# GpSimd waits for a landing ahead of every seventh gather, and TensorE gathers 17 of a turn's 52 tiles

## The chip, the cores and the metric

The kernel runs on one core of one Trainium2 chip. The metric is the device time of one execution in microseconds (us). All inputs lie in HBM at the start and the result is back in HBM at the end. Five engines work beside each other: TensorE (PE in the profile, PEld for its weight loads), VectorE (DVE), ScalarE (ACT), GpSimd (POOL) and SyncE (SP), which here only issues transfers. They are tied together by counting semaphores alone.

## The reference

A layer of a graph network: the node features are normalised, each edge takes the features of its source node, adds its own, and the sum over a node's edges goes through two dense layers.

```python
h = jnp.maximum(_layernorm(x, axis=-1), 0.0)        # 6250 nodes x 64
msg = jax.nn.relu(h[src] + edge_attr)               # 206250 edges x 64
agg = jax.ops.segment_sum(msg, dst, num_segments=h.shape[0])
h = h + agg
h = jax.nn.relu(h @ W1 + b1)
x = x + h @ W2 + b2
```

The edges are sorted by `dst`; `src` is random. The gather `h[src]` is what the kernel spends its time on.

## The kernel before

The edges are cut into 124 chunks of 13 tiles of 128 edges. Four chunks make a turn; chunk `(t, u)` is the `u`-th of turn `t`, and there are 31 turns. Turn 0 and the turns 28 to 30 (`EARLY_TURNS`) are written out, turns 1 to 27 are a hardware loop on every engine.

Each chunk's 13 rows of source features come by two ways. GpSimd gathers most tiles with an indirect DMA a tile (`gather_rows`, L360), from the table `h_table` in HBM. The other tiles are TensorE's: `PE_TILES` says how many in each chunk of a turn, (4, 4, 4, 4) before. For such a tile ScalarE and VectorE compare the keys of its edges with the block numbers and write a one-hot matrix (`compare_keys`, L635, L639 and L728, into one of two `keyhot` buffers). TensorE then multiplies it with the table, held in SBUF as a high and a low half, in 14 matmuls of 448 columns (`candidates`, L1084), into one of four PSUM banks `ps_cand`. A column block holds 7 candidate nodes; VectorE masks them (L843, `picked`) and reduces (L849) into the chunk's `gath`.

When all 13 tiles of chunk c are there, VectorE adds the edge features (`sum_edges`, L879), applies the relu and splits off the first and last node of each partition (L889, two instructions), and reduces (L899). These three steps of chunk c stand between the picks of chunk c + 1. TensorE scatters the two ends of each partition into a window of the node sums (`scatter_chunk`, L383), for two chunks at a time in the loop, behind the candidate tiles of the second of two chunks. VectorE adds the window to `agg` (L920). The parts of the dense layers that are complete are woven into the last turns.

The order on GpSimd is the program's. Ahead of a chunk it waits for its indices and for the sum of the chunk four before, whose `gath` it overwrites. Within a chunk some gathers wait for a candidate count:

```python
gather_rows(u, n, gathered[u], {i * n // m: pe_before(old_t, old_u, i) + 1 for i in range(m)})
```

This ties gather `i * n // m` of chunk c to tile i of chunk c - 2: `cands_ready` is raised by the last matmul of each of TensorE's tiles. GpSimd can therefore not run more than two chunks ahead of TensorE. VectorE's picks wait for the same semaphore, and so do the comparisons of the chunk after next. TensorE, for its part, waits for `masked` (a pick is done) before it overwrites a bank. SP reloads the index pair of two chunks once all their gathers have landed, the keys (from `key_table`) once both chunks' comparisons are done and the edge features (832 KB for two chunks) once they are summed.

Of the kernel before, what the change touches and what calls it, by code (L numbers as in the profile page):

```python
# [29 lines left out]
SLOTS = 4  # L30
# [39 lines left out]
EARLY_TURNS = range(28, TURNS)  # L70
# [2 lines left out]

PE_TILES = (4, 4, 4, 4)
PE_FIRST = (3, 4, 4, 4)
PE_LAST = ((4, 4, 4, 4), (3, 4, 3, 4), (3, 3, 2, 2))
PE_MAX = max(PE_TILES)
PE_TURN = sum(PE_TILES)  # L80

assert PE_FIRST[-1] == PE_TILES[-1] and PE_MAX == max(*PE_FIRST, *PE_LAST[0], *PE_LAST[1], *PE_LAST[2])
CAND = GROUP
KEY_BLOCKS = N_GROUPS
DVE_BLOCKS = 2
CAND_BANKS = 4
F16 = mybir.dt.float16
BF16 = mybir.dt.bfloat16
# [14 lines left out]
def pool_tiles(t, u):  # L103
    return TILES_PER_CHUNK - pe_tiles(t, u)


def pe_before(t, u, i=0):

    if isinstance(t, int):
        return sum(pe_tiles(c // SLOTS, c % SLOTS) for c in range(t * SLOTS + u)) + i  # L110
    return t * PE_TURN + (sum(PE_FIRST) - PE_TURN + sum(PE_TILES[:u]) + i)

# [7 lines left out]

def cand_bank(t, u, i):
    if isinstance(t, int) and t == 0:
        return (sum(PE_FIRST[:u]) + i + PE_TURN - sum(PE_FIRST)) % CAND_BANKS
    if isinstance(t, int) and t in EARLY_TURNS:
        return (pe_before(t, u, i) - pe_before(EARLY_TURNS[0], 0)) % CAND_BANKS
    return (sum(PE_TILES[:u]) + i) % CAND_BANKS


def bank_uses_before(t, u, i):

    if isinstance(t, int):
        used = [pe_before(k // SLOTS, k % SLOTS, j) + 1 for k in range(t * SLOTS + u + 1)
                for j in range(pe_tiles(k // SLOTS, k % SLOTS))
                if (k < t * SLOTS + u or j < i) and cand_bank(k // SLOTS, k % SLOTS, j) == cand_bank(t, u, i)]
        return used[-1] if used else None
    place = sum(PE_TILES[:u]) + i
    same = [q for q in range(place) if q % CAND_BANKS == place % CAND_BANKS]
    if same:  # L140
        return pe_before(t, 0, same[-1] + 1)
    return pe_before(t, 0, [q for q in range(PE_TURN) if q % CAND_BANKS == place % CAND_BANKS][-1] + 1 - PE_TURN)

# [21 lines left out]
def build(nc, x_rows, x_cols, src_t, src_keys, src_cands, dst_t, base_t, edges_t, w1, b1, w2, b2, out):  # L167
# [8 lines left out]
    with ExitStack() as ctx:  # L176
# [174 lines left out]
        again_out = sem("again_out")  # L351
        again_stored = sem("again_stored")

        def gather_rows(u, tiles, signal, released=None):

            for r in range(tiles):
                if released is not None and r in released:
                    nc.gpsimd.wait_ge(cands_ready, released[r])
                    nc.gpsimd.sem_inc(slot_taken, 1)
                nc.gpsimd.indirect_dma_start(  # L360
                    out=gath[u][:, r, :], out_offset=None, in_=h_table,
                    in_offset=bass.IndirectOffsetOnAxis(ap=idx[u][:, r:r + 1], axis=0),
                ).then_inc(signal, 16)
# [5 lines left out]
        def back(t, u, n):  # L369

            turns = (n - u + SLOTS - 1) // SLOTS
            return t - turns, u - n + turns * SLOTS
# [151 lines left out]
        @block.gpsimd  # L524
        def _(pool):
            nc.gpsimd.iota(iota_i[:, :], [[1, P]], base=0, channel_multiplier=0).then_inc(iota_made, 1)
            nc.gpsimd.iota(iota_p[:, :], [[0, 1]], base=0, channel_multiplier=1).then_inc(iota_made, 1)

            nc.gpsimd.iota(key_iota_i[:, :], [[P, KEY_BLOCKS]], base=0, channel_multiplier=1).then_inc(iota_made, 1)

            for g in range(N_GROUPS):
                pool.wait_ge(mean_ready, g + 1)
                centre(nc.gpsimd, g).then_inc(centred, 1)

            pool.wait_ge(h_stored, 16 * N_GROUPS)
            for u in range(SLOTS):
                pool.wait_ge(idx_loaded[u // PAIR], 16)
                gather_rows(u, pool_tiles(0, u), gathered[u])  # L540

            def gather_chunk(t, u):
                pool.wait_ge(idx_loaded[u // PAIR], t * 16 + 16)

                pool.wait_ge(summed, t * SLOTS + (u + 1 - SLOTS))

                old_t, old_u = back(t, u, 2)
                n, m = pool_tiles(t, u), pe_tiles(old_t, old_u)
                gather_rows(u, n, gathered[u], {i * n // m: pe_before(old_t, old_u, i) + 1 for i in range(m)})

            with pool.Fori(1, EARLY_TURNS[0]) as t:
                for u in range(SLOTS):
                    gather_chunk(t, u)
            for t in EARLY_TURNS:
                for u in range(SLOTS):
                    gather_chunk(t, u)

            pool.wait_ge(flag_ready, 1)
            flag = pool.value_load(outside_i[0:1, 0:1], min_val=0, max_val=P)
            with pool.If(flag > 0):  # L560
                with pool.Fori(0, N_CHUNKS) as c:
                    pool.wait_ge(g_free, c + 1)
                    pool.wait_ge(g_idx_loaded, c * 16 + 16)
                    pool.sem_inc(slot_taken, 1)
                    gather_rows(0, TILES_PER_CHUNK, g_gathered)
# [649 lines left out]
```

## Time and profile before

| | |
|---|---|
| median of 3 runs | 1792.23 us (1790.06 to 1795.24) |
| the profiled execution's own time | 1790.18 us |
| its span, first to last instruction | 1788.4 us |
| TensorE busy, share of the span | 1493.7 us, 84% |
| VectorE busy | 1298.7 us, 73% |
| ScalarE busy | 792.9 us, 44% |
| GpSimd busy | 1108.8 us, 62%, 1125 gathers |
| mean granted TensorE clock | 0.925 of 2.4 GHz |

All five views come from one execution. Matmuls overlap, so their durations add up to more than the busy time, and the pace is to be read from their starts. GpSimd's busy time of a gather is the making of its descriptors, not the transfer. "Issue" as a releaser stands for time in which nothing that the profile shows was waited for, "remote" for a semaphore update whose maker the profile does not name.

### The profile page before, as it was taken

The numbers are of one execution on the slowest core, as the hardware profiler recorded it, in microseconds if no ns is written. First come the engines' busy times: TensorE is split into PE (matmuls) and PEld (weight loads), VectorE is DVE, ScalarE is ACT, GpSimd is POOL, SyncE is SP. The second block draws the span as 40 slices with busy tenths as digits, with TensorE's granted clock in tenths as the row PEclk, the third lists the DMA queues.
The fourth block names the chain that finished last, engine by engine and source line by source line (L and its number), as shares of the span: only waits on it lengthen the run. The fifth ranks groups of instructions, "written<-read, shape, count | busy, mean of one in ns | idle before, by whom it ended". The sixth has DMA issues, their size and how long they took to land.

```text
span 1788.4 us, 25018 instructions
## 1 busy us (share of the span) xinstructions
PE 1493.7 (84%) x7491; PEld 724.3 (41%) x7491; DVE 1298.7 (73%) x2068; ACT 792.9 (44%) x883; POOL 1108.8 (62%) x1139
## 2 busy tenths in 40 slices
PE   5687888898988888888888888889888888889675
PEld 2243444343444444444434443444444444444232
DVE  8576777776777777777767777777677677779466
ACT  5244445444544454444444444444454445444221
POOL 5776666565666566666666666666566656668661
PEclk9789999898999998999989999999999999999796
DMA  4312222122122121221222212212212222122120
GB/s 165 93 45 73 56 61 72 46 73 71 47 72 65 53 72 49 70 72 47 72 65 54 72 49 69 71 47 73 72 47 72 63 55 72 47 72 73 46 58 22
DMA packets 67305, 115.14 MB, mean 64 GB/s; under 512 B 29826, under 2 KB 32898, under 8 KB 67282
## 3 DMA queue, kind: packets, MB, share of 16 engines
q1 hardware_dynamic: 30274, 75.86, 13.1%
q0 software_dynamic: 36000, 36.94, 10.4%
q10 hardware_dynamic: 1008, 2.06, 0.3%
q8 instruction: 11, 0.18, 0.0%
q14 instruction: 12, 0.10, 0.0%
HBM read 111.43 MB, written 3.34 MB: 64 GB/s over the span
## 4 chain that ended last, share of the span: by engine, by line
PE 69%; issue 14%; DVE 11%; another core or an unknown queue 4%; POOL 1%; DVEq 1%; DMA 1%; ACT 0%; SPq 0%; ACTq 0%
PE ps_cand L1084 66%; DVE parts L889 3%; DVE gath L849 2%; DVE picked L843 2%; PE ps L383 1%; POOL gath L360 1%; DVE ends L899 1%; PE ps_edge L412 1%; DVE keyhot L728 0%; DVEq L910 0%; PE ps_edge L427 0%; DVE xh L879 0%; DMA xh<-x_rows 0%; DMA h_table<-xh 0%
## 5 line engine op out<-in xcount | busy, mean ns | idle before, releaser
L360 POOL DMA_INDIRECT gath<-h_table,idx_pair x1125 | 1101.4, 979 | 636.1 <-issue 322.2
L1084 PE MATMUL ps_cand<-table_hi,keyhot 128*128 128x448 f16 x3388 | 1244.4, 367 | 106.9 <-issue 105.3
L1084 PE MATMUL ps_cand<-table_lo,keyhot 128*128 128x448 f16 x3388 | 1243.3, 367 | 95.2 <-issue 94.5
L843 DVE TENSOR_TENSOR picked<-ps_cand,cand_mask 128x448 f32<-128x448 f32 x487 | 300.5, 617 | 407.8 <-remote 304.2
L1084 PEld LDWEIGHTS ps_cand<-table_hi,keyhot 128*128 128x128 f16 x3388 | 341.3, 101 | 470.3 <-issue 192.9
L1084 PEld LDWEIGHTS ps_cand<-table_lo,keyhot 128*128 128x128 f16 x3388 | 341.2, 101 | 456.0 <-issue 184.7
L635 ACT ACTIVATE keyhot<-key_pair,key_bias 128x512 f16<-128x512 f16 (+2 forms) x600 | 375.3, 701 | 232.1 <-remote 124.1
L626 ACT ACTIVATE ps_edge<-edge_pair 128x832 f32<-128x832 f32 x108 | 93.7, 868 | 609.6 <-DVE parts L889 340.7
L849 DVE TENSOR_REDUCE gath<-picked 128x64 f32<-128x448 f32 x487 | 297.8, 612 | 4.1
L639 ACT ACTIVATE keyhot<-keyhot,hot_bias 128x2560 f16<-128x2560 f16 (+2 forms) x120 | 287.2, 2393 | 3.9
L899 DVE TENSOR_REDUCE ends<-parts 128x128 f32<-128x1664 f32 x124 | 232.5, 1875 | 0.0
L889 DVE SCALAR_TENSOR_TENSOR parts<-ps_edge,side 128x832 f32<-128x832 f32 x216 | 210.2, 1014 | 10.3 <-issue 10.3
L879 DVE TENSOR_TENSOR ps_edge<-gath,ps_edge 128x832 f32<-128x832 f32 x108 | 109.9, 1018 | 0.0
L728 DVE TENSOR_SCALAR keyhot<-key_pair,key_iota 128x512 f16<-128x512 f16 (+2 forms) x268 | 86.2, 366 | 1.2 <-DMA key_pair<-key_table 0.7
L383 PE MATMUL ps<-onehot,ends 128*64 128x64 f32 x496 | 38.4, 248 | 30.8 <-issue 29.7
L920 DVE TENSOR_TENSOR agg<-agg,ps 128x64 f32 x124 | 27.1, 219 | 50.0 <-DVE agg L920 24.2
L418 ACT ACTIVATE xh<-ps_edge,b_sb 64x448 f32<-64x448 f32 (+2 forms) x14 | 8.8, 629 | 109.2 <-PE ps_edge L412 109.1
L412 PE MATMUL ps_edge<-agg,w_sb 128*64 128x448 f32 (+2 forms) x28 | 19.4, 792 | 37.8 <-DVE x_sq L437 15.8
L383 PEld LDWEIGHTS ps<-onehot,ends 128*64 128x64 f32 x496 | 25.7, 147 | 62.1 <-issue 61.0
L889 DVE SCALAR_TENSOR_TENSOR parts<-xh,side 128x832 f32<-128x832 f32 x32 | 49.5, 1588 | 0.0
L861 DVE TENSOR_TENSOR onehot<-iota_f,place 128x128 f32<-128x128 f32 x124 | 35.0, 282 | 2.7 <-remote 2.7
L412 PEld LDWEIGHTS ps_edge<-agg,w_sb 128*64 128x64 f32 x28 | 3.6, 176 | 43.1 <-DVE x_sq L437 18.8
(77 smaller groups left out, 165.4 us busy)
## 6 DMA issues: line engine op xcount, KB each, us to landing
edge_pair<-edges_t SPq DMA_DIRECT2D x62, 832.0 KB
gath<-h_table,idx_pair POOLq DMA_INDIRECT x1125
key_pair<-key_table SPq DMA_DIRECT2D x62, 256.0 KB
h_table<-xh SPq DMA_DIRECT2D x7, 224.0 KB, 4.0
out<-x_sq SPq DMA_DIRECT2D x6, 224.0 KB
idx_pair<-src_t SPq DMA_DIRECT2D x62, 13.0 KB
xh<-x_rows ACTq DMA_DIRECT2D x4, 224.0 KB, 5.2
dst_i<-dst_t ACTq DMA_DIRECT2D x1, 806.0 KB, 7.7
```

The costliest lines, as they stand in the source:

```text
L360: nc.gpsimd.indirect_dma_start(out=gath[u][:, r, :], out_offset=None, in_=h_table, in_offset=bass.IndirectOffsetOnAxis(ap=idx[u][:, r:r + ...
L383: last = nc.tensor.matmul(bank[k * D:(k + 1) * D, 0:WIN], ends[u][:, k, :], onehot[u][:, k, :], start=True, stop=True)
L626: nc.scalar.activation(edge_near, edge[u], ACT.Copy).then_inc(edge_copied, 1)
L635: last = nc.scalar.activation(keyhot[u % 2][:, a, 0:n], key[u][:, P * PE_MAX - n:], ACT.Abs, bias=key_bias[:, a:a + 1])
L639: nc.scalar.activation(keyhot[u % 2][:, DVE_BLOCKS:, 0:n], keyhot[u % 2][:, DVE_BLOCKS:, 0:n], ACT.Relu, bias=hot_bias[:, 0:1], scale=-1.0 ...
L728: last = nc.vector.tensor_scalar(keyhot[u % 2][:, a, 0:n], key[u][:, P * PE_MAX - n:], key_iota[:, a:a + 1], 1.0 / SCALE, ALU.is_equal, AL ...
L843: nc.vector.tensor_tensor(picked[i][:, :, :], ps_cand[buf][:, 0:D * CAND].rearrange("p (d b) -> p d b", b=CAND), mask.to_broadcast([P, D, ...
L849: nc.vector.tensor_reduce(gath[u][:, pool_tiles(t, u) + i, :], picked[i][:, :, :], AX_X, ALU.add).then_inc(selected, 1)
L879: nc.vector.tensor_tensor(edge_near if near(t) else edge_sum, gath[u][:, :, :], edge_near if near(t) else edge[u], ALU.add).then_inc(summe ...
L889: last = nc.vector.scalar_tensor_tensor(out=parts[:, k, :, :], in0=(edge_near if near(t) else edge_sum).rearrange("p r d -> p d r"), scala ...
L899: nc.vector.tensor_reduce(ends[u][:, :, :], parts[:, :, :, :], AX_X, ALU.add).then_inc(ends_ready, 1)
L1084: last = nc.tensor.matmul(bank[:, 0:D * CAND], keyhot[u % 2][:, a, i * P:(i + 1) * P], half[:, a, :, :].rearrange("p d b -> p (d b)"), sta ...
```

## The change

TensorE takes five tiles of the second chunk of a turn in the loop (17 of 52 tiles), so GpSimd gathers 35 instead of 36. `PE_MAX` becomes 5, and everything that is laid out by it grows: the keys of a chunk in `key_table` and `key_pair` (640 instead of 512), `keyhot`, `src_c`, `cand_mask`. The written-out turns keep their numbers of tiles. As 17 is no multiple of the four banks, `place_bank` gives the last place of a turn bank 2. And ahead of each gather whose number in the turn is a multiple of `REST_AFTER`, GpSimd waits until the gather before it has landed. In the loop these are the gathers 0, 7, 14, 21 and 28 of a turn; in the last three turns (116 gathers) the count runs on, which makes 17 rests.

```diff
-PE_TILES = (4, 4, 4, 4)
+PE_TILES = (4, 5, 4, 4)
...
+REST_AFTER = 7
...
+def place_bank(place):
+    whole = PE_TURN // CAND_BANKS * CAND_BANKS
+    return place % CAND_BANKS if place < whole else (place - whole + CAND_BANKS // 2) % CAND_BANKS
...
-    return (sum(PE_TILES[:u]) + i) % CAND_BANKS
+    return place_bank(sum(PE_TILES[:u]) + i)
...
+        def landed(t, u, r):
+
+            if r == 0:
+                t, u = back(t, u, 1)
+                r = pool_tiles(t, u)
+            if isinstance(t, int):
+                count = 16 * (pool_through(t, u) - pool_tiles(t, u) + r)
+            else:
+                count = t * (16 * pool_tiles(1, u)) + 16 * (pool_tiles(0, u) - pool_tiles(1, u) + r)
+            nc.gpsimd.wait_ge(gathered[u], count)
+
+        def rests(t, u):
+
+            if isinstance(t, int):
+                ahead = sum(pool_tiles(c // SLOTS, c % SLOTS) for c in range(EARLY_TURNS[0] * SLOTS, t * SLOTS + u))
+            else:
+                ahead = sum(pool_tiles(1, k) for k in range(u))
+            return [r for r in range(pool_tiles(t, u)) if (ahead + r) % REST_AFTER == 0]
+
+        def gather_rows(u, tiles, signal, released=None, resting=(), t=None):
 
             for r in range(tiles):
+                if r in resting:
+                    landed(t, u, r)
+                    if r not in released:
+                        nc.gpsimd.sem_inc(slot_taken, 1)
                 if released is not None and r in released:
                     nc.gpsimd.wait_ge(cands_ready, released[r])
                     nc.gpsimd.sem_inc(slot_taken, 1)
...
+                gather_rows(u, n, gathered[u], {i * n // m: pe_before(old_t, old_u, i) + 1 for i in range(m)},
+                            rests(t, u), t)
```

On GpSimd, the second chunk of a turn in the loop before: `gath1` is the chunk's buffer, `cands_ready` the count of TensorE's finished tiles.

```order
L358 REGISTER_ALU [waits summed]
L360 DMA gath1<-h_table,idx_pair0 128x64 [waits cands_ready]
L360 DMA gath1<-h_table,idx_pair0 128x64
L358 REGISTER_ALU
L360 DMA gath1<-h_table,idx_pair0 128x64 [waits cands_ready]
L360 DMA gath1<-h_table,idx_pair0 128x64
L358 REGISTER_ALU
L360 DMA gath1<-h_table,idx_pair0 128x64 [waits cands_ready]
L360 DMA gath1<-h_table,idx_pair0 128x64
L358 REGISTER_ALU
L360 DMA gath1<-h_table,idx_pair0 128x64 [waits cands_ready]
L360 DMA gath1<-h_table,idx_pair0 128x64 x2
```

The same chunk on GpSimd of the change (its L389 is L360 of before); `gathered1` counts the landings of this chunk's gathers.

```order
L387 REGISTER_ALU [waits summed]
L389 DMA gath1<-h_table,idx_pair0 128x64 [waits cands_ready]
L389 DMA gath1<-h_table,idx_pair0 128x64
L387 REGISTER_ALU
L389 DMA gath1<-h_table,idx_pair0 128x64 [waits cands_ready]
L389 DMA gath1<-h_table,idx_pair0 128x64
L387 REGISTER_ALU
L389 DMA gath1<-h_table,idx_pair0 128x64 [waits cands_ready]
L369 ISA
L389 DMA gath1<-h_table,idx_pair0 128x64 [waits gathered1]
L387 REGISTER_ALU
L389 DMA gath1<-h_table,idx_pair0 128x64 [waits cands_ready]
```

Eight gathers stand there instead of nine, and the sixth of them, the 14th of the turn counted from 0, now also waits for the landing of the fifth.

On VectorE, the picks of the last chunk of a turn in the loop of the change, with the sums of the chunk before between them; the number behind `ps_cand` is the bank.

```order
L873 TENSOR_TENSOR picked1<-ps_cand2,cand_mask 128x448
L919 ISA [waits ends_ready,summed]
L919 SCALAR_TENSOR_TENSOR parts<-ps_edge,side 128x832
L919 ISA
L919 SCALAR_TENSOR_TENSOR parts<-ps_edge,side 128x832
L879 TENSOR_REDUCE gath3<-picked1 128x64 [waits masked]
L872 REGISTER_ALU
L873 ISA [waits cands_ready]
L873 TENSOR_TENSOR picked2<-ps_cand3,cand_mask 128x448
L929 TENSOR_REDUCE ends2<-parts 128x128 [waits parted]
```

They go on, still on VectorE of the change, with the last pick of the turn:

```order
L879 TENSOR_REDUCE gath3<-picked2 128x64 [waits masked]
L872 REGISTER_ALU
L873 ISA [waits cands_ready]
L873 TENSOR_TENSOR picked3<-ps_cand2,cand_mask 128x448
L879 TENSOR_REDUCE gath3<-picked3 128x64 [waits masked]
```

The last pick reads bank 2 again, two tiles after the pick of `picked1`; before, the four picks of this chunk read banks 0, 1, 2 and 3.

## Rows read from the trace of the kernel before

**Rows 1.** The page, parts 1 and 4: busy time; chain that ended last

```profile
PE 1493.7 (84%) x7491; PEld 724.3 (41%) x7491; DVE 1298.7 (73%) x2068; ACT 792.9 (44%) x883; POOL 1108.8 (62%) x1139
PE 69%; issue 14%; DVE 11%; another core or an unknown queue 4%; POOL 1%; DVEq 1%; DMA 1%; ACT 0%; SPq 0%; ACTq 0%
```

**Rows 2.** Instructions that touch gath: count, duration min/median/max ns, first and last start

```profile
L360 POOL DMA_INDIRECT gath<-h_table,idx_pair x1125: 938/944/4195, 25.9 to 1749.5; - x188
...
L879 DVE TENSOR_TENSOR ps_edge<-gath,ps_edge x108: 1009/1019/1030, 123.6 to 1592.7; 128x832 f32<-128x832 f32 x108
L879 DVE TENSOR_TENSOR xh<-gath,edge_pair x16: 1002/1016/1067, 46.0 to 1771.3; 128x832 f32<-128x832 f32 x16
```

**Rows 3.** Timeline of GpSimd: start us, duration us, instruction, idle before

```profile
826.96 0.94 POOL L360 DMA_INDIRECT gath<-h_table,idx_pair  x1 [2.26 <-PE ps_cand L1084]
...
836.94 0.94 POOL L360 DMA_INDIRECT gath<-h_table,idx_pair  x1 [0.30 <-issue]
840.58 0.94 POOL L360 DMA_INDIRECT gath<-h_table,idx_pair  x1 [2.70 <-remote]
...
853.07 0.95 POOL L360 DMA_INDIRECT gath<-h_table,idx_pair  x1 [0.31 <-issue]
857.15 0.94 POOL L360 DMA_INDIRECT gath<-h_table,idx_pair  x1 [3.13 <-remote]
```

**Rows 4.** Chain of waits in order of time, 780 to 880 us: start, us

```profile
838.50 0.20 PE ps L383
838.70 1.09 issue
839.79 0.56 PE ps L383 x7
...
852.61 0.78 issue
...
853.73 1.77 issue
```

**Rows 5.** Timeline of VectorE, same stretch

```profile
839.96 0.62 DVE L843 TENSOR_TENSOR picked<-ps_cand,cand_mask 128x448 f32<-128x448 f32 x1 [3.72 <-PE ps_cand L1084]
...
856.52 0.62 DVE L843 TENSOR_TENSOR picked<-ps_cand,cand_mask 128x448 f32<-128x448 f32 x1 [1.56 <-remote]
```

**Rows 6.** Sums of waits: us in total, times, longest

```profile
DVE picked L843 <- remote: 304.2, 90, 17.0
...
POOL gath L360 <- remote: 181.8, 71, 5.4
...
POOL gath L360 <- PE ps_cand L1084: 119.2, 70, 4.2
```

**Rows 7.** Timeline of TensorE at either clock

```profile
799.80 0.35 PE L1084 MATMUL ps_cand<-table_lo,keyhot 128*128 128x448 f16 x1
799.99 0.35 PE L1084 MATMUL ps_cand<-table_hi,keyhot 128*128 128x448 f16 x1
...
816.09 0.58 PE L1084 MATMUL ps_cand<-table_hi,keyhot 128*128 128x448 f16 x1
816.46 0.58 PE L1084 MATMUL ps_cand<-table_lo,keyhot 128*128 128x448 f16 x1
```

**Rows 8.** Windows: us, busy of PE, PEld, DVE, ACT, POOL; clock, DMA share, GB/s

```profile
164.00:1592.00 1428.00, 1237.24 (x6241) 599.17 (x6241) 1044.60 (x1666) 671.76 (x730) 888.73 (x937) 0.94 0.23 63
1592.00:1788.00 196.00, 145.28 (x716) 71.83 (x714) 136.03 (x200) 55.59 (x74) 111.94 (x99) 0.84 0.20 53
```

**Rows 9.** Transfers of 781.77 to 785.77 us in 40 slices; timelines, 40 to 62 us

```profile
GB/s 0 0 0 20 164 123 21 0 0 0 0 0 0 0 0 0 102 164 41 21 0 0 0 0 0 0 0 0 0 0 0 0 0 0 0 0 0 0 0 0
...
43.48 0.94 POOL L360 DMA_INDIRECT gath<-h_table,idx_pair  x1 [0.30 <-issue]
...
46.00 1.04 DVE L879 TENSOR_TENSOR xh<-gath,edge_pair 128x832 f32<-128x832 f32 x1 [0.93 <-issue]
```

**Rows 10.** Timeline of VectorE near the end

```profile
1683.04 0.62 DVE L843 TENSOR_TENSOR picked<-ps_cand,cand_mask 128x448 f32<-128x448 f32 x1 [11.28 <-remote]
```

More of the change, by code:

```diff
@@ L80 @@
 PE_TURN = sum(PE_TILES)
-assert PE_FIRST[-1] == PE_TILES[-1] and PE_MAX == max(*PE_FIRST, *PE_LAST[0], *PE_LAST[1], *PE_LAST[2])
+assert PE_FIRST[-1] == PE_TILES[-1] and PE_MAX >= max(*PE_FIRST, *PE_LAST[0], *PE_LAST[1], *PE_LAST[2])
 CAND = GROUP
@@ L118, in pool_through @@
     return t * pool_tiles(1, u) + pool_tiles(0, u)
+def place_bank(place):
+    whole = PE_TURN // CAND_BANKS * CAND_BANKS
+    return place % CAND_BANKS if place < whole else (place - whole + CAND_BANKS // 2) % CAND_BANKS
 def cand_bank(t, u, i):
     if isinstance(t, int) and t == 0:
-        return (sum(PE_FIRST[:u]) + i + PE_TURN - sum(PE_FIRST)) % CAND_BANKS
+        return place_bank(sum(PE_FIRST[:u]) + i + PE_TURN - sum(PE_FIRST))
     if isinstance(t, int) and t in EARLY_TURNS:
         return (pe_before(t, u, i) - pe_before(EARLY_TURNS[0], 0)) % CAND_BANKS
-    return (sum(PE_TILES[:u]) + i) % CAND_BANKS
+    return place_bank(sum(PE_TILES[:u]) + i)
 def bank_uses_before(t, u, i):
@@ L138, in bank_uses_before @@
     place = sum(PE_TILES[:u]) + i
-    same = [q for q in range(place) if q % CAND_BANKS == place % CAND_BANKS]
+    same = [q for q in range(place) if place_bank(q) == place_bank(place)]
     if same:
         return pe_before(t, 0, same[-1] + 1)
-    return pe_before(t, 0, [q for q in range(PE_TURN) if q % CAND_BANKS == place % CAND_BANKS][-1] + 1 - PE_TURN)
+    return pe_before(t, 0, [q for q in range(PE_TURN) if place_bank(q) == place_bank(place)][-1] + 1 - PE_TURN)
 EARLY_AT = EARLY_CHUNK + 5
@@ L352, in build @@
         again_stored = sem("again_stored")
-        def gather_rows(u, tiles, signal, released=None):
+        def landed(t, u, r):
[14 more added lines that the diff above has]
+        def gather_rows(u, tiles, signal, released=None, resting=(), t=None):
             for r in range(tiles):
+                if r in resting:
+                    landed(t, u, r)
+                    if r not in released:
+                        nc.gpsimd.sem_inc(slot_taken, 1)
                 if released is not None and r in released:
@@ L548, in gather_chunk @@
                 n, m = pool_tiles(t, u), pe_tiles(old_t, old_u)
-                gather_rows(u, n, gathered[u], {i * n // m: pe_before(old_t, old_u, i) + 1 for i in range(m)})
+                gather_rows(u, n, gathered[u], {i * n // m: pe_before(old_t, old_u, i) + 1 for i in range(m)},
+                            rests(t, u), t)
             with pool.Fori(1, EARLY_TURNS[0]) as t:
```

## The prediction

> **What bounds the kernel now.** I read the page's first lines, then the two tile rows that give the pace, then one stretch of a few turns on three engines, then the sums of waits, and last the end of the program.
>
> The page says that TensorE is busy 84% of the span and carries 69% of the chain that ended last, with another 14% as "issue", time in which the engine waited for nothing that the profile shows [rows 1]. Taken alone this reads as "TensorE is full; a 17th tile in a turn can only cost". The pace says otherwise. The in-loop sums of the edge features run 108 times from 123.6 to 1592.7 us: 1469.1 / 107 = 13.73 us a chunk, 54.9 us a turn [rows 2]. At full clock two matmuls start 0.19 us apart, so a tile of 14 takes 2.65 us and the 16 tiles of a turn 42.3 us [rows 7]. The two pairs of scatters leave gaps of some 1.0 us each (0.20 and 0.56 us of busy time in one pair [rows 4]): 2 us. The granted clock is 0.94 in the loop [rows 8], so 12% of the time, 6.6 us a turn, is spent at 1.2 GHz with starts 0.37 us apart [rows 7], and half of it, 3.3 us, is lost. 42.3 + 2 + 3.3 = 47.6. The remaining 7.3 us of a turn are the stalls.
>
> Where they lie: on GpSimd, gathers start 1.25 us apart (0.94 busy, 0.30 idle), then comes a pause: the gather at 836.94 is followed by one at 840.58, and the one at 853.07 by one at 857.15 [rows 3]. TensorE stalls within the same pause: 1.09 us up to 839.79; 0.78 us from 852.61 and 1.77 us from 853.73, with a single matmul between [rows 4]. VectorE, too, goes on only then: its pick at 839.96 had waited 3.72 us, the one at 856.52 1.56 us [rows 5]. The pick at 839.96 waits for a count of finished tiles; yet TensorE had already begun the scatters at 838.50, which stand behind the last tile of that chunk [rows 4]. So the tile was finished, and the news of it was 1.5 us late. My reading: while gathers follow each other without a break, TensorE's signals are held back; after some 10 to 12 us TensorE itself stalls, since it cannot get rid of what it has finished; GpSimd then runs into its own wait for a candidate count, pauses, and the pause lets the signals out. In sum VectorE waits 304 us for picks with an unknown releaser, and GpSimd 182 + 119 us [rows 6]. 301 us over 27 turns are 11 us a turn: GpSimd's 36 gathers (45.0 us) plus 9.9 us of pauses make the 54.9 us.
>
> **The change, part by part.**
>
> *One gather less in a turn.* GpSimd issues 35 in place of 36: 43.75 us.
>
> *Five rests in a turn*, ahead of gathers 0, 7, 14, 21 and 28. A rest lasts from the start of the gather before to its landing, plus the restart. Landing: a window of 4 us that begins with the gather issued at 781.77 shows its packets in the 17th to 20th of 40 slices, so they end 2.0 us after its start [rows 9]; the sum at 46.00, which had waited 0.93 us, began 2.52 us after the last gather of its chunk (43.48), beside other loads [rows 9]. Restart: TensorE's release at 839.79 to the gather at 840.58, 0.79 us. So two gathers stand 2.79 to 3.31 us apart where they stood 1.25: a rest costs 1.54 to 2.06 us. Most will be like the first, those beside the 832 KB edge load like the second or worse: I take 1.85. Five cost 9.25 us, and GpSimd's turn is 43.75 + 9.25 = 53.0 us (51.5 to 54.1). Queued behind the rest on GpSimd are only gathers; for them the sums on VectorE wait, one chunk later, and SP's reload of the index pair, two chunks ahead. GpSimd breaks even with 54.9 us at (54.9 - 43.75) / 5 = 2.23 us a rest.
>
> *A 17th tile on TensorE.* 14 matmuls, 2.65 us: 47.6 + 2.65 = 50.3 us without stalls. Seven gathers and a rest make a cycle of 10.6 us, of which the last pause begins after 8.7. The stalls began 11.7 and 12.0 us after the restart of the gathers (838.70 - 826.96, 852.61 - 840.58 [rows 3, 4]), so they should hardly begin. That is the cover: TensorE's turn fits under GpSimd's 53.0. If stalls stay as they are, it is 57.6 us.
>
> *VectorE* is busy 1044.6 of 1428 us [rows 8], 40.2 us a turn; the tile adds a pick and a reduction, 0.62 + 0.61 us, so 41.4, below 53.0.
>
> *The banks.* With 17 tiles on four banks the last tile of a turn takes bank 2, which the tile two before it used, not four. TensorE then has 2.65 us, one tile's time, for that tile's signal and pick, where all others have 7.95. When the signal is held this costs up to 4 us, once a turn; prompt, nothing. TensorE has 2.7 us of room to 53.0. Together with key comparisons that wait for late counts I add 0.5 us to the turn: 53.5.
>
> *Wider key tiles.* 640 columns in place of 512 in the loads (320 KB, not 256) and in one chunk's comparisons on ScalarE, engine and queue both with room. Ahead of the loop the masks grow from 3360 to 4200 elements a partition and the quotients by a quarter: an estimate of 1 us.
>
> *The end.* From 1592 to 1788 us VectorE is busy 136 of 196 us [rows 8]; one of its waits there is 11.28 us [rows 10], again for a tile. 116 gathers (145 us) with 17 rests (31 us), 2.5 us of landing and the 17.1 us behind the last sum [rows 2] make 196 us: the same as now, now with GpSimd as the bound. Earlier signals help VectorE. I take -5 us (0 to -15).
>
> Sum: 1788.4 - 27 x (54.9 - 53.5) - 5 + 1 = 1746.6 us of span. What lies around the span was 1.8 us (1790.18 against 1788.4): **1748 us**. The profiled execution is 2 us below the median 1792.23, which I leave.
>
> **A rule against it.** The row shows a finished tile whose waiter goes on 1.5 us later, and at the same instant as GpSimd's pause ends [rows 3 to 5]. The Trainium skill, "TensorE: Matmul & The Clock Gate", section on the cost of the per-tile semaphore tail, gives an increment some 26 ns. By that, TensorE's signals are never late, rests set nothing free, and the sum would be that of rival 2. No row here supports so short a delay in these pauses; the sum above goes without this rule.
>
> **Rivals.**
>
> 1. *The rest is too short.* The two pauses that I can read a release from took 3.64 and 4.08 us from gather to gather [rows 3]; a rest gives 2.79. If it fails to free TensorE, the old pauses stay beside the rests. Of 9.9 us of pauses a turn, each that stays adds: slower from 54.9 - 53.0 = 1.9 us a turn on, a fifth of them. With half, 27 x (5 - 1.9) = +84 us: 1874. For it: the pauses in the profile are all longer than a rest. Against: TensorE is not yet stalled when the rest comes. 17%.
> 2. *The signals were never held*: TensorE is the bound, GpSimd's pauses are plain waits for it. Then 27 tiles of 2.65 us come on top, +72 us: 1862. Against: the three engines' common restart. 5%.
> 3. *The gain is larger*: rests at their low end (1.54 us), stalls gone, clock better, no cost at bank 2. 27 x (54.9 - 51.5) = 92, and 10 at the end: 1790 - 102 + 1 = 1689. 12%.
> 4. *It cancels*: rests beside edge loads reach 2.2 us and bank 2 takes the rest; 1787 to 1798 us. 8%, nearly all of it "same".
>
> Forecast (1715 to 1786): 58%.
>
> **How the numbers follow.** The median may be told from no change at about 0.3%, 5.4 us. Faster: 58 + 12 = 70%. Same: 7%. Slower: rivals 1 and 2 and a remnant of 4, 23%. Range: at the low end half of rival 3 is left out, 1705; at the top, the unknown share of old pauses that stay is taken in up to half a microsecond a turn past break-even, 1790 + 14: 1805. That leaves out about 2 in 10. The forecast's own range is 1715 to 1786.
>
> **What would show it.** Right: pace of the in-loop sums near 13.4 us; rests of 2.9 to 3.3 us every seventh gather, and no pause with a wait for TensorE between them; TensorE's "issue" share well under 14%; VectorE's longest wait for a pick under 2.5 us in the loop; last gather near 1727 (1746.6 less 17.1 and 2.5). Wrong: pauses over 3.2 us between rests, TensorE stalls that begin ahead of a rest, or a wait of several us ahead of the turn's last tile. The prediction falls with the size of a rest (2.23 us) and with whether it frees TensorE.

## The result and the profile after

The changed kernel takes **1807.9 us** (median of 10 runs, 1802.25 to 1813.03) against 1792.05 us (10 runs, 1787.34 to 1795.54) for the kernel before: ratio 1.0085, 95% interval 1.007 to 1.010. It is slower by 0.85%, a small difference but clear of the spread of the runs. Forecast was 1748 us, range 1705 to 1805, with 0.70 for faster: wrong in sign and outside the range. The profiled execution took 1802.82 us, its span is 1801.0 us and its mean granted clock 0.917 (before: 1790.18, 1788.4, 0.925).

The page's part 1 after the change, and the rows of gath as in [rows 2]:

```profile
PE 1506.9 (84%) x7869; PEld 755.8 (42%) x7869; DVE 1332.8 (74%) x2122; ACT 825.2 (46%) x883; POOL 1072.5 (60%) x1112
```

```profile
L389 POOL DMA_INDIRECT gath<-h_table,idx_pair x1098: 938/944/4350, 26.4 to 1781.5; - x183
L909 DVE TENSOR_TENSOR ps_edge<-gath,ps_edge x108: 1014/1021/1030, 109.5 to 1587.6; 128x832 f32<-128x832 f32 x108
```

The shares of busy time hardly differ from [rows 1]; they say nothing about the loss. The sums of waits do (engine, line, what it waited for, us in total, times, longest):

```profile
ACT ps_edge L656 <- DVE parts L919: 470.8, 84, 9.3
POOL gath L389 <- issue: 379.0, 963, 2.4
DVE ps_edge L909 <- DMA gath<-h_table,idx_pair: 212.1, 50, 5.6
...
POOL gath L389 <- PE ps_cand L1114: 174.2, 86, 4.7
...
POOL gath L389 <- DMA gath<-h_table,idx_pair: 133.5, 46, 4.6
DVE picked L873 <- PE ps_cand L1114: 127.5, 67, 5.6
...
DVE picked L873 <- remote: 21.9, 12, 8.9
```

One of [rows 6]'s waits has shrunk, as the change meant: VectorE waited 304 us for picks with an unknown releaser and now waits 22 (with its waits that name TensorE: 403 us before, 149 after). But a wait is there that the kernel before did not have (its sums waited 1.1 us in all): VectorE's sum waits 212 us for gathered rows. GpSimd has become the last.

One turn of GpSimd (start us, duration, instruction, idle time before it); all gathers left out have 0.30 or 0.31 us of idle time before them:

```profile
815.89 0.94 POOL L389 DMA_INDIRECT gath<-h_table,idx_pair  x1 [0.31 <-issue]
819.12 0.94 POOL L389 DMA_INDIRECT gath<-h_table,idx_pair  x1 [2.29 <-issue]
...
826.61 0.94 POOL L389 DMA_INDIRECT gath<-h_table,idx_pair  x1 [0.30 <-issue]
829.90 0.94 POOL L389 DMA_INDIRECT gath<-h_table,idx_pair  x1 [2.35 <-PE ps_cand L1114]
...
837.46 0.94 POOL L389 DMA_INDIRECT gath<-h_table,idx_pair  x1 [0.30 <-issue]
842.55 0.94 POOL L389 DMA_INDIRECT gath<-h_table,idx_pair  x1 [4.15 <-PE ps_cand L1114]
...
853.34 0.94 POOL L389 DMA_INDIRECT gath<-h_table,idx_pair  x1 [2.29 <-DMA gath<-h_table,idx_pair]
...
864.05 0.94 POOL L389 DMA_INDIRECT gath<-h_table,idx_pair  x1 [2.29 <-PE ps_cand L1114]
```

Five pauses stand exactly where the five rests are and none elsewhere. Four take 3.23 to 3.29 us from gather to gather, 1.98 to 2.04 over the usual 1.25; the one ahead of gather 21 takes 5.09, 3.84 over. The releaser named changes from rest to rest and doesn't matter: at these places GpSimd waits for its own gather first. 43.75 + 4 x 1.98 + 3.84 = 55.5 us a turn: that is the whole turn. The other turns look the same: in turns 2 to 27, all pauses outside the rests come to 0.3 us a turn.

What hangs on it, on VectorE and TensorE, behind the long rest:

```profile
850.15 1.03 DVE L909 TENSOR_TENSOR ps_edge<-gath,ps_edge 128x832 f32<-128x832 f32 x1 [5.36 <-DMA gath<-h_table,idx_pair]
...
851.62 0.62 DVE L873 TENSOR_TENSOR picked<-ps_cand,cand_mask 128x448 f32<-128x448 f32 x1
...
852.29 0.56 PE L1114 MATMUL ps_cand<-table_hi,keyhot 128*128 128x448 f16 x1 [7.45 <-issue]
```

The sum waits 5.36 us for rows; the pick queued behind it empties the bank that TensorE's last tile of the turn wants; TensorE stands for 7.45 us. Such a stall, of 6.3 to 8.4 us, stands ahead of the turn's last tile in every turn but turn 2, where it is 2.0 us. It costs nothing that shows: GpSimd has hardly a pause outside its rests, and rests_only below, which uses no bank again early, leaves GpSimd idle for as long.

**Why one rest is long.** The transfers in the 5 us behind the gather of 837.46, in 40 slices, and their issues on SP:

```profile
GB/s 106 53 160 53 373 160 426 160 373 373 426 426 426 426 426 426 426 352 430 213 295 254 234 410 303 279 410 295 201 98 82 61 41 21 20 0 0 0 0 0
...
q1 hardware_dynamic: 274, 1.09, 60.8%
q0 software_dynamic: 64, 0.07, 3.9%
```

```profile
837.09 0.01 SPq L515 DMA_DIRECT2D edge_pair<-edges_t  x1
839.27 0.69 SPq L505 DMA_DIRECT2D key_pair<-key_table  x1
```

The 832 KB edge load is issued 0.37 us ahead of that gather, the key load (now 320 KB) behind it; the last packets land in the 35th slice, at 4.3 us. In the 4 us behind the gather of 815.89 no other load is in flight. The edge load goes out behind a sum (that of 834.99), and the sums now follow GpSimd, so that the long rest falls at the same gather of every turn. The timelines of the whole loop bear it out. In 25 of the turns 2 to 27 the load is issued 0.3 to 1.3 us ahead of gather 20, and the rest behind that gather takes 4.57 to 5.59 us. In turn 2 it is issued 0.95 us behind gather 20, and the rest takes 3.23. The 104 other rests take 3.09 to 3.38 us. And it is not the place in the turn: in rest_21_out below the load falls beside the rest ahead of gather 0 or of gather 14 in 12 turns, and there these rests take 4.92 to 5.68 us. What the edge load and the key load each add isn't separated.

**Start and end.** Time of the sum that opens turn 2, and the windows up to it and from the last in-loop sum on (busy us and instructions of PE, PEld, DVE, ACT, POOL; clock), for after; [rows 8] has the last window of before:

```profile
156.74 1.02 DVE L909 TENSOR_TENSOR ps_edge<-gath,ps_edge 128x832 f32<-128x832 f32 x1
```

```profile
0.00:157.00 157.00, 118.37 (x611) 61.32 (x612) 131.78 (x223) 76.21 (x87) 98.15 (x98) 0.91 0.35 107
...
1587.00:1801.00 214.00, 144.48 (x715) 71.44 (x712) 135.78 (x198) 55.58 (x74) 123.71 (x116) 0.82 0.20 52
```

In the kernel before that sum begins at 180.58, and GpSimd has by then done 115 instructions, 17 more than here (of gathers, 101 for 83):

```profile
0.00:181.00 181.00, 125.39 (x607) 60.16 (x608) 128.97 (x221) 73.71 (x87) 117.87 (x115) 0.89 0.32 93
```

Call the gathers that are issued ahead of what the next sum needs GpSimd's **lead**. Before, it keeps a lead of 16 to 19 gathers through the whole loop; after, of 1 or 2. So the changed kernel is 23.9 us earlier at turn 2, since it has issued 18 gathers less, and pays for them at the end: at the last sum of the loop 116 gathers are left in place of 97 (the window in [rows 8] begins 0.7 us earlier and counts 99), and the last stage takes 213.4 us in place of 195.7. The sum over three parts: start -23.9, loop 25.75 turns x (55.57 - 54.84) = +18.8, end +17.7: +12.6 us, the difference of the spans.

### The profile page after: what moved, and what is told of

It reads as the page before. It is cut to its first block and busy times, and to the rows that moved or that the text cites. A ratio compares the mean times of both kernels' runs of the same rounds, so it can differ in the third digit from the quotient of the medians.

```text
span 1801.0 us, 26161 instructions
## 1 busy us (share of the span) xinstructions
PE 1506.9 (84%) x7869; PEld 755.8 (42%) x7869; DVE 1332.8 (74%) x2122; ACT 825.2 (46%) x883; POOL 1072.5 (60%) x1112
## 3 DMA queue, kind: packets, MB, share of 16 engines
HBM read 114.74 MB, written 3.38 MB: 66 GB/s over the span
## 5 line engine op out<-in xcount | busy, mean ns | idle before, releaser
L389 POOL DMA_INDIRECT gath<-h_table,idx_pair x1098 | 1064.9, 970 | 704.3 <-issue 379.0
L1114 PE MATMUL ps_cand<-table_hi,keyhot 128*128 128x448 f16 x3577 | 1303.8, 364 | 210.3 <-issue 113.5
L1114 PE MATMUL ps_cand<-table_lo,keyhot 128*128 128x448 f16 x3577 | 1300.5, 364 | 0.6 <-issue 0.6
L1114 PEld LDWEIGHTS ps_cand<-table_hi,keyhot 128*128 128x128 f16 x3577 | 358.5, 100 | 580.8 <-issue 167.3
L1114 PEld LDWEIGHTS ps_cand<-table_lo,keyhot 128*128 128x128 f16 x3577 | 358.8, 100 | 337.8 <-issue 37.3
L665 ACT ACTIVATE keyhot<-key_pair,key_bias 128x512 f16<-128x512 f16 (+2 forms) x600 | 390.4, 726 | 178.2 <-PE ps_cand L1114 108.1
L873 DVE TENSOR_TENSOR picked<-ps_cand,cand_mask 128x448 f32<-128x448 f32 x514 | 316.8, 616 | 158.1 <-PE ps_cand L1114 127.5
L879 DVE TENSOR_REDUCE gath<-picked 128x64 f32<-128x448 f32 x514 | 314.8, 613 | 5.0
L758 DVE TENSOR_SCALAR keyhot<-key_pair,key_iota 128x512 f16<-128x512 f16 (+3 forms) x268 | 88.8, 376 | 0.8 <-DMA key_pair<-key_table 0.3
L909 DVE TENSOR_TENSOR xh<-gath,edge_pair 128x832 f32<-128x832 f32 x16 | 16.5, 1030 | 33.5 <-issue 17.1
```

The lines of the kernel that those rows point to most:

```text
L389: nc.gpsimd.indirect_dma_start(out=gath[u][:, r, :], out_offset=None, in_=h_table, in_offset=bass.IndirectOffsetOnAxis(ap=idx[u][:, r:r + ...
L665: last = nc.scalar.activation(keyhot[u % 2][:, a, 0:n], key[u][:, P * PE_MAX - n:], ACT.Abs, bias=key_bias[:, a:a + 1])
L758: last = nc.vector.tensor_scalar(keyhot[u % 2][:, a, 0:n], key[u][:, P * PE_MAX - n:], key_iota[:, a:a + 1], 1.0 / SCALE, ALU.is_equal, AL ...
L873: nc.vector.tensor_tensor(picked[i][:, :, :], ps_cand[buf][:, 0:D * CAND].rearrange("p (d b) -> p d b", b=CAND), mask.to_broadcast([P, D, ...
L879: nc.vector.tensor_reduce(gath[u][:, pool_tiles(t, u) + i, :], picked[i][:, :, :], AX_X, ALU.add).then_inc(selected, 1)
L909: nc.vector.tensor_tensor(edge_near if near(t) else edge_sum, gath[u][:, :, :], edge_near if near(t) else edge[u], ALU.add).then_inc(summe ...
```

## The experiments

Runs that were made together stand under one letter; the kernel before had a median of 1792.1 us in the first set, 1769.8 in A, 1789.3 in B, 1768.8 in C and 1792.1 in D. That spread, 1.3%, is larger than what the change does, so ratios are read within a letter, and stages within a trace. Where turns of two letters are compared, as for all differences from the kernel before, which has traces in the first set and in D only, some tenths of a us a turn can be the set's. A turn is four chunks, from the sum that opens turn 2 to the last in the loop (103 chunks); idle is the turn less GpSimd's gathers at 1.25 us.

| kernel | tiles, rests a turn | sum of turn 2 | last sum | span | turn | idle | end | median us | ratio (95%) |
|---|---|---|---|---|---|---|---|---|---|
| before | 16, 0 | 180.6 | 1592.7 | 1788.4 | 54.84 | 9.84 | 195.7 | 1792.1 | 1 |
| the change | 17, 5 | 156.7 | 1587.6 | 1801.0 | 55.57 | 11.82 | 213.4 | 1807.9 | 1.0085 |
| A tile_only | 17, 0 | 172.8 | 1541.9 | 1735.2 | 53.17 | 9.42 | 193.3 | 1740.3 | 0.9837 (0.9818 to 0.9856) |
| A rests_only | 16, 5 | 163.4 | 1631.6 | 1842.6 | 57.02 | 12.02 | 211.0 | 1842.4 | 1.0405 (1.0385 to 1.0425) |
| A no_rests_end | 17, 5 | 160.9 | 1594.7 | 1811.8 | 55.68 | 11.93 | 217.1 | 1813.4 | 1.0245 (1.0229 to 1.0261) |
| A rests_shifted | 17, 5 | 157.2 | 1569.8 | 1784.5 | 54.86 | 11.11 | 214.7 | 1786.3 | 1.0091 (1.0075 to 1.0108) |
| B change_again | 17, 5 | 161.8 | 1596.2 | 1809.7 | 55.71 | 11.96 | 213.5 | 1813.1 | 1.0141 (1.0109 to 1.0173) |
| B three_rests | 17, 3 | 174.7 | 1608.3 | 1805.8 | 55.67 | 11.92 | 197.5 | 1802.7 | 1.0075 (1.0052 to 1.0099) |
| B banks_spread | 17, 0 | 178.1 | 1556.7 | 1750.1 | 53.54 | 9.79 | 193.5 | 1752.5 | 0.9794 (0.9766 to 0.9821) |
| B tiles_18 | 18, 0 | 177.1 | 1531.1 | 1722.7 | 52.58 | 10.08 | 191.6 | 1723.9 | 0.9634 (0.9606 to 0.9662) |
| C rest_21_out | 17, 4 | 161.9 | 1599.3 | 1791.0 | 55.82 | 12.07 | 191.7 | 1794.1 | 1.0138 (1.0108 to 1.0169) |
| C rests_half | 17, 5 to 0 | 158.3 | 1585.6 | 1778.3 | 55.43 | 11.68 | 192.7 | 1783.0 | 1.0083 (1.0056 to 1.0109) |
| C tiles_18_rests | 18, 5 | 160.7 | 1572.4 | 1780.7 | 54.83 | 12.33 | 208.3 | 1782.0 | 1.0065 (1.0045 to 1.0086) |
| D before_again | 16, 0 | 175.7 | 1592.2 | 1789.4 | 55.01 | 10.01 | 197.2 | 1791.1 | 0.9987 (0.997 to 1.0003) |

The column "end" falls into two groups, by the lead and not by the rests of the last turns. Where 96 to 102 gathers are left at the last sum, the end takes 191.6 to 197.5 us, rest_21_out with all its 17 rests there among them; where 115 or 116 are left, it takes 208.3 to 217.1 us, no_rests_end without a rest there among them.

The edits below are against the changed kernel.

**tile_only**, the fifth tile without rests:

```
-            return [r for r in range(pool_tiles(t, u)) if (ahead + r) % REST_AFTER == 0]
+            return []
```

> The change without its rests: TensorE still takes 17 tiles, GpSimd 35 gathers. Theory A (in the change GpSimd's own sequence of gathers and rests sets the pace, 35 x 1.25 + 4 x 1.98 + 1 x 3.83 = 55.5 us a turn; the rests do free TensorE, which the 17th tile needs): the stalls of before come back on top of the 17th tile, 54.9 + 2.65 = 57.6 us a turn, and held signals at the reused bank add to it: 1860 us or more. Theory B (the rests are nearly free and the 17th tile with its bank used again two tiles later is what costs, TensorE waits 7.8 us ahead of the turn's last tile): like the change or a little below, 1795 to 1815 us.

Both fell. The tile alone is the gain: 1740.3 us. Its sums of waits (same columns as above) have no wait of VectorE's sums in the loop for rows; what VectorE and GpSimd wait for is TensorE, as in [rows 6]:

```profile
DVE picked L873 <- remote: 186.0, 73, 21.3
POOL gath L389 <- PE ps_cand L1114: 155.7, 93, 4.2
...
POOL gath L389 <- remote: 136.9, 60, 3.7
```

**rests_only**, the rests on the old split of tiles:

```
-PE_TILES = (4, 5, 4, 4)
+PE_TILES = (4, 4, 4, 4)
...
-            return [r for r in range(pool_tiles(t, u)) if (ahead + r) % REST_AFTER == 0]
+            return [r for r in range(pool_tiles(t, u)) if (ahead + r) % REST_AFTER == 0 and (isinstance(t, int) or ahead + r < 35)]
```

> The change with 16 tiles for TensorE and 36 gathers, five rests in a turn as before (ahead of 0, 7, 14, 21, 28), and so no bank used again early. Theory A: one gather more in the same sequence, 55.5 + 1.25 = 56.8 us a turn, 27 x 1.25 = 34 us over the change: 1835 to 1850 us, with hardly any TensorE stall. Theory B: without the tile that costs, 1790 us or less.

In time a hit for the theory that GpSimd with its rests sets the pace: 1842.4 us. But "hardly any TensorE stall" did not come; TensorE waits 217 us for picks, and GpSimd's pace covers it. 106 of the 108 in-loop sums now wait for rows:

```profile
DVE ps_edge L909 <- DMA gath<-h_table,idx_pair: 399.7, 106, 6.4
...
PE ps_cand L1114 <- DVE picked L873: 217.0, 81, 4.5
```

**no_rests_end**, no rests in the last three turns:

```
+            return [] if isinstance(t, int) else [r for r in range(pool_tiles(t, u)) if (ahead + r) % REST_AFTER == 0]
```

> The change with no rests in the last three turns (17 rests fewer), the loop unchanged. Theory A: from the last in-loop sum to the end the change takes 213.4 us against 195.8 before; 17 rests of 1.98 us are 34 us of GpSimd's time, so the stretch falls back to about 196 us: 1788 to 1796 us. Theory B: the end does not hang on GpSimd: 1805 to 1810 us.

Missed: the end takes 217 us without its rests. At the last sum of the loop 115 gathers are left, as many as in the change, so it is the missing lead and not the rests of the end that makes the end long.

**rests_shifted**, each rest in the loop one gather later:

```
+            return [r for r in range(pool_tiles(t, u)) if (ahead + r) % REST_AFTER == (0 if isinstance(t, int) else 1)]
```

> The change with the loop's rests one gather later (ahead of 1, 8, 15, 22, 29), the same number of them. In the change the rest ahead of gather 21 waits for a gather issued at the same time as the edge load of 832 KB and comes out at 5.08 us from gather to gather, the four others at 3.23. The gather ahead of 22 was 1.5 us quicker in landing. Theory A: 1.4 to 1.85 us less a turn, 38 to 50 us: 1758 to 1772 us. Theory B, or if a rest's length doesn't matter: 1805 to 1810 us.

The direction is right and the size little over half: the rest behind the edge load shrinks only to

```profile
835.59 0.94 POOL L389 DMA_INDIRECT gath<-h_table,idx_pair  x1 [3.05 <-DMA gath<-h_table,idx_pair]
```

3.05 us of idle time for 4.15. The changed kernel itself was not run in A; the nearest is no_rests_end, which has the same loop, but for the places of the rests, and no rests in the last turns. The kernel gains 27 us on it (1786.3 to 1813.4): 21 us in the turns (0.82 us each), 3.7 at the start and 2.4 at the end.

**change_again**, the changed kernel unedited, for runs beside the others of B:

> The change once more, to have it on the same chip as the next three, since the kernel before took 1770 us on one chip and 1792 on another. If the change is bound by its own gathers and rests (fixed lengths), its time is the same 1808 us on any chip and the ratio to before varies, 1.008 to 1.022; if both kernels speed up alike, the ratio stays 1.0085.

1813.1 us, ratio 1.014: within the first alternative's ratios, 5 us above its time. As the kernel before was not fast in B, this run tells little; the better witness is no_rests_end, with 55.68 us a turn in A, where the kernel before took 1769.8 us. Nor is it the chip alone: B and C carry the same chip number, and the kernel before took 1789.3 us in one and 1768.8 in the other.

**three_rests**, a rest at every twelfth gather:

```
-REST_AFTER = 7
+REST_AFTER = 12
```

> The change with a rest ahead of every 12th gather: 3 in a turn (0, 12, 24), 17 tiles as in the change. Theory C (GpSimd's turn is 35 x 1.25 us and its idle time; without rests it stands idle 9.3 us a turn by itself, and five rests make it 11.9): three rests are 3 x 1.98 = 5.9 us and take the place of as much of the pauses that come by themselves, so the time is near that of the kernel with the tile alone, ratio 0.984 to 0.995. Theory D (each rest comes on top, whatever else GpSimd waits for): three fifths of the way from the tile alone to the change, ratio 1.00 or more.

Theory D by its ratio, 1.0075. Two rests fewer leave GpSimd's idle time nearly as it was (11.92), although the three rests themselves take only 6.6 us of it. Other pauses, most of them waits for TensorE's tiles, take 5.3 us; tile_only has 9.4 us of them and no rests. So 6.6 us of rests put 4.1 us of other pauses out of the way: rests replace a part of the pauses and come on top of the others. GpSimd keeps a lead of 15, and the end, with 10 rests for 17, is 197.5 us. The runs of this kernel spread more than the others, 1795.9 to 1811.5 us, and the traced one is 5 us above the median, so its turn is rather too long.

**banks_spread**, tiles alone with another order of banks:

```
+    return (0, 1, 2, 3, 0, 1, 2, 0, 3, 1, 0, 2, 3, 0, 1, 2, 3)[place]
```

> The 17th tile without rests, and the banks in an order in which none is used again sooner than three tiles later (0 1 2 3 0 1 2 0 3 1 0 2 3 0 1 2 3), where the tile alone used one again two tiles later and TensorE had a wait of up to 5.1 us there once a turn. If TensorE's wait for the bank counts, 1 to 3 us less a turn: ratio 0.955 to 0.975. If GpSimd's turn sets the pace whatever TensorE does there: 0.98 to 0.986.

53.54 us a turn against 53.17, in two sets; the ratio, 0.979 against tile_only's 0.984, lies just below the range of the second alternative. The reuse of bank 2 after two tiles costs at most what two sets leave open, some 0.4%, and not the 1 to 3 us a turn of the first.

**tiles_18**, no rests, five tiles in two chunks:

```
-PE_TILES = (4, 5, 4, 4)
+PE_TILES = (4, 5, 5, 4)
...
+    return (0, 1, 2, 3, 0, 1, 2, 0, 1, 3, 0, 1, 2, 3, 0, 1, 2, 3)[place]
```

> Without rests, TensorE takes 18 tiles of a turn (4, 5, 5, 4), GpSimd 34, banks again at least three tiles apart. Theory C: each gather moved away takes 1.25 us off the turn as long as TensorE (18 x 2.65 + 2 = 49.7 us and the clock's loss) still fits: 34 us less than with 17, ratio 0.960 to 0.970. If TensorE is the bound by then: no better than 17, ratio 0.98 or more.

Theory C: 1723.9 us, 3.7% below the kernel before and the fastest of all; 28.7 us less than banks_spread of the same set, where 34 were expected. TensorE's clock is 0.99 in its loop where before it was 0.94 [rows 8] (window 177 to 1531, same columns):

```profile
177.00:1531.00 1354.00, 1285.83 (x6920) 647.59 (x6921) 1097.35 (x1755) 718.30 (x722) 835.53 (x877) 0.99 0.24 66
```

**rest_21_out**, the long rest left out:

```
+            return [r for r in range(pool_tiles(t, u)) if (ahead + r) % REST_AFTER == 0 and (isinstance(t, int) or ahead + r != 21)]
```

> The change with four rests a turn in place of five: the one ahead of gather 21, which lies beside the loads of edges and keys and takes 3.83 us more than the spacing (the others 1.98), is left out. Theory A (the size of that one rest tips the sum): 3.83 us a turn go and at most what a short rest would have freed, about 1.9 us, comes back, so 53.6 to 54.0 us a turn for 55.6 and a GpSimd idle time of 9.9 to 10.3 us; with the kernel before at 1790 us it runs in 1755 to 1770 us. Theory B (each rest comes on top of pauses that the other engines make anyway, and those grow when a rest goes, as three rests for five showed): 55.2 to 55.7 us a turn, 1798 to 1812 us.

Theory B's turn, 55.8 us; only the end is shorter, 191.7, and with it the time, 4 us below the range. With four short rests GpSimd alone would need 43.75 + 7.9 = 51.7 us a turn. But the four aren't all short: in 12 of 26 turns the edge load now falls beside one of them, and they take 8.9 us a turn in place of 7.9. And GpSimd now runs ahead and meets its waits for TensorE's tiles, other pauses of 2.6 us a turn. As with three rests, the rests replace a part of tile_only's 9.4 us and come on top of what is left.

**tiles_18_rests**, tiles_18 with the five rests:

> TensorE gathers five tiles in two chunks of a turn (18 tiles of 52, GpSimd 34) and GpSimd rests at every seventh gather. Theory M (the turn is GpSimd's gathers at 1.25 us and its idle time, and rests bring that idle time to about 11.9 us whatever TensorE's share is, for 10.1 without them): 42.5 + 11.9 = 54.4 us a turn and a last stage of about 212 us; 1785 to 1800 us with the kernel before at 1790, some 65 us more than the same kernel without rests. Theory R (with more tiles TensorE is what the others wait for, and rests pay by freeing its signals): no more than the 1724 us that it takes without rests.

Theory M, 3 us below its range: 58 us slower than tiles_18, though in another set of runs. Rests bring the idle time to 11.8, 12.0 and 12.3 us with 17, 16 and 18 tiles.

**rests_half**, rests up to turn 14 and none from turn 15:

```
+REST_TURNS = 15
...
+            return [] if isinstance(t, int) else [r for r in range(pool_tiles(t, u)) if (ahead + r) % REST_AFTER == 0]
...
+                            rests(t, u) if rest else (), t)
...
+            with pool.Fori(1, REST_TURNS) as t:
                 for u in range(SLOTS):
                     gather_chunk(t, u)
+            with pool.Fori(REST_TURNS, EARLY_TURNS[0]) as t:
+                for u in range(SLOTS):
+                    gather_chunk(t, u, False)
```

> The change with five rests a turn in turns 1 to 14 and none from turn 15 to the end. Theory L (the stage of the last turns takes longer in the change because GpSimd has lost its lead over VectorE by then, and thirteen turns without rests give it back): turns of 55.6 us up to turn 14 and of about 53.2 us after, and from the last sum in the loop to the end 190 to 198 us for 213; with the kernel before at 1790 us, 1755 to 1768 us. Rival (the last stage is longer for the rests' sake no more than for the lead's; what lengthens it is the fifth tile's place in the order or the state the rests left long before): the stage stays at 208 to 218 us, 1775 to 1788 us.

Theory L's stages came (55.8 us a turn with rests, 53.5 without, in one execution; end 192.7), its time, 1783.0 us, did not: I had left out that the lead must be built. The turn between takes 75.7 us, in which GpSimd issues 51 gathers for 35:

```profile
828.00:904.00 76.00, 48.73 (x234) 22.37 (x233) 41.68 (x67) 26.73 (x28) 47.92 (x51) 0.80 0.21 54
904.00:1586.00 682.00, 617.50 (x3243) 306.58 (x3241) 529.13 (x845) 343.60 (x359) 425.49 (x449) 0.96 0.24 65
```

This turn also shows what TensorE does beside a long row of gathers. GpSimd, TensorE and VectorE in it:

```profile
858.38 0.94 POOL L390 DMA_INDIRECT gath<-h_table,idx_pair  x1 [2.30 <-DMA gath<-h_table,idx_pair]
...
889.62 0.94 POOL L390 DMA_INDIRECT gath<-h_table,idx_pair  x1 [0.30 <-issue]
895.81 0.94 POOL L390 DMA_INDIRECT gath<-h_table,idx_pair  x1 [5.25 <-remote]
```

```profile
864.32 0.35 PE L1118 MATMUL ps_cand<-table_lo,keyhot 128*128 128x448 f16 x1
...
870.42 0.35 PE L1118 MATMUL ps_cand<-table_hi,keyhot 128*128 128x448 f16 x1 [1.21 <-issue]
871.85 0.35 PE L1118 MATMUL ps_cand<-table_lo,keyhot 128*128 128x448 f16 x1 [1.08 <-issue]
873.96 0.53 PE L1118 MATMUL ps_cand<-table_hi,keyhot 128*128 128x448 f16 x1 [1.76 <-issue]
876.75 0.53 PE L1118 MATMUL ps_cand<-table_lo,keyhot 128*128 128x448 f16 x1 [2.25 <-issue]
```

```profile
883.22 0.62 DVE L877 TENSOR_TENSOR picked<-ps_cand,cand_mask 128x448 f32<-128x448 f32 x1 [17.53 <-remote]
895.19 0.62 DVE L877 TENSOR_TENSOR picked<-ps_cand,cand_mask 128x448 f32<-128x448 f32 x1 [9.89 <-remote]
```

26 gathers follow each other from 858.38 to 889.62. TensorE's first stall ends at 870.42, 12.0 us after they began, and from then until 894.95 single matmuls start 0.7 to 3.5 us apart with waits for nothing that the profile shows; VectorE's picks wait 17.5 and 9.9 us. One pick belongs to each tile of 14 matmuls, so the tile of a pick can be counted off: that of the pick at 883.22 ended with the matmul of 864.32, 18.6 us before the pick began. And the pick began while the gathers still followed each other. Here no pause of GpSimd let the signal out.

**before_again**, the kernel before, for its trace:

> The kernel before once more, unchanged, for its trace: its median was 1792, 1789, 1770 and 1769 us in four sets of runs, 1.3% apart, more than the change moves it. Theory P (the pauses between GpSimd's gathers fall differently, the work being the same): where this run is near 1770 us, the turn is about 54.1 us in place of 54.84, GpSimd idle for 9.1 us of it, and the end stage stays at 194 to 197 us. Rival (start or end stage differ by 20 us, as with the lead that rests cost): turns of 54.8 us and a shorter start or end. Near 1790 us the trace should match the first one in each stage to within 3 us, and the question stays open.

It ran at 1791.1 us with an end stage of 197.2 us; its start is 4.9 us shorter than in the first trace and its loop 4.4 us longer. So what makes 1769 us of the same program in other sets stays open.

## Why the prediction was wrong

**The step that failed is the price of a rest, and what it was weighed against.** The cause is the mechanism that the prediction named itself, GpSimd's gathers and rests one behind the other; it was mis-sized, past the point where it pays. By span the forecast was 1746.6 us and 1801.0 were measured, 54.4 us more. The loop alone is 56.6 us over its forecast (+18.8 for -37.8). The start is 24.9 us under and the end 22.7 us over, and that these two nearly cancel is luck. In the prediction's order:

- *One gather less, 43.75 us*: right. The 1.25 us from gather to gather without a pause are the same in every kernel here. That a turn is these gathers and GpSimd's idle time is then mere bookkeeping; it becomes an explanation only in the kernels with five rests, where the idle time is the rests.
- *A rest costs 1.85 us (1.54 to 2.06), break-even 2.23*: too low, and this is the step that failed. Four cost 1.98 and the one beside the edge load 3.84: 11.8 us in place of 9.25, 2.35 in the mean, past the break-even that the text itself gave. With it the prediction's own sum is 55.5 us a turn for 53.0; measured are 55.57. The 2.0 us to the last packet was right, but from there to the next gather it is 1.23 us where I had put TensorE's 0.79. And "the second or worse" stood beside the edge load, yet I priced it within a spread of five equal rests; that the load follows the sums, and so meets the same rest in every turn, could be read from the program.
- *Without rests the stalls stay and a turn takes 57.6 us*: wrong, and the larger error in judgement. tile_only takes 53.17. I had laid the tile's 2.65 us on TensorE's turn, although the prediction had itself read the turn as GpSimd's: 45.0 + 9.9. By that reading a gather less is 1.25 us less whatever TensorE does; measured are 1.67 from before to tile_only across two sets, 1.34 from rests_only to no_rests_end within A and 0.96 from banks_spread to tiles_18 within B. Against this base rests save nothing. Within a set they add 2.51 us a turn with 17 tiles in A (no_rests_end less tile_only) and 2.17 in B (change_again less banks_spread, whose banks differ); across sets 2.0 to 2.2 with 16 tiles and 2.25 with 18.
- *Rests free TensorE*: half right. Runs of seven gathers end before the 12 us after which stalls begin. From the sum that opens turn 2 to the last in the loop TensorE stood for more than 0.3 us ahead of 172 candidate matmuls before; after, ahead of 28, of which 26 open the last tile of a turn. The signals are not free of delay, though, and they were later than the "1.5 us" of the prediction, which is only a lower bound: the tile of the pick at 839.96 had ended at 833.21, 6.75 us earlier. Over the loop, the picks that VectorE stood idle for (over 0.3 us) came 6.5 us behind the end of their tile before, in the median of 109, and 3.4 us after, in the median of 64. VectorE's idle time ahead of picks in the loop fell from 331 to 112 us. But these stalls were only part of what the pauses in the kernel before contain. GpSimd's pauses are what its waits for tiles leave, some 9.4 to 10.1 us a turn with 16, 17 or 18 tiles; putting 11.8 us of rests in their place trades a smaller pause for a larger one.
- *The banks, +0.5 us; wider key tiles*: the wait ahead of the turn's last tile is there (7.45 us in the turn shown, where "up to 4 us" was said), covered by GpSimd's pace; without rests the order of banks makes no difference that shows. No run takes the wider key tiles by themselves.
- *The end, -5 us*: wrong, +17.7. I counted 116 gathers there, but in the kernel before only 97 are left at that point, since GpSimd is 19 ahead. Its mirror image is a start that is 23.9 us shorter, which I did not see either.

By rivals: rival 4 had the mechanism (rests beside edge loads past break-even, 8%), with "reach 2.2 us" where one in five reaches 3.84. Rival 1's condition, old pauses beside the rests, did not come with five rests (0.3 us a turn); it did with three or four. Against rival 2 speak tile_only, which is faster with its 27 tiles more, and the picks that begin long after their tile's end, 18.6 us in the turn of rests_half. What was to be seen: rests of 2.9 to 3.3 us held for four of five, no other pause between them held in nearly all turns, the pace of 13.4 us did not (13.89), VectorE's longest wait for a pick in the loop was 3.4 us where "under 2.5" was said, the last gather came at 1781.5 and not 1727. The sign of being wrong, a wait of several us ahead of the turn's last tile, was there.

What stays open: why GpSimd's waits for TensorE add up to nearly the same time with 16, 17 and 18 tiles; how TensorE's stalls and late signals come about, and whether the gathers are their cause, since no run takes the gathers away; and how much of the long rest each of the two loads makes. A shorter rest, one that waits for the gather before the last, was not tried.

## What to carry to other kernels

When a wait is added to take the place of other waits, first ask what the kernel does without it, with the rest of the change in place; here that kernel was the fast one, and the added waits cost 2.0 to 2.5 us a turn in three settings. Price a wait for a landing at each place where it stands, with what is in flight there: a load whose issue follows the same loop meets it every time. And look at how far the gathering engine runs ahead: a lost lead makes the start look faster and comes back at the end.

## What the runs showed of the hardware

- A wait for the landing of an indirect gather of 128 rows takes GpSimd from 1.25 to 3.23 us between gathers with the queues otherwise empty (last packet at 2.0 us), and to 5.09 beside an 832 KB and a 320 KB load (last packet at 4.3). Over turns 2 to 27 of the change it is 3.09 to 3.38 us, and 4.57 to 5.59 us beside the loads.
- Beside 26 gathers in a row TensorE went, after 12.0 us, down to one matmul in 0.7 to 3.5 us; a pick began 18.6 us after the end of its tile and had waited 17.5 us. The kernel before shows the same beginning at 11.7 and 12.0 us. In the trace TensorE waits for nothing named, and that the gathers are the cause is not shown. The Trainium skill, "TensorE: Matmul & The Clock Gate", section on the cost of the per-tile semaphore tail, gives some 26 ns for each semaphore increment that queues behind others. No run here times an increment by itself; in such stretches the way from a tile's end to its waiter is longer by far.
- The same program had medians of 1768.8 to 1792.1 us in five sets of runs; two of these sets, with 1789.3 and 1768.8 us, carry the same chip number.
